# One recurrence scan of 2048 elements per key channel, and the bias-key weight kept by a maximum over an axis of one

**Profile.** The page is one execution under the profiler, slowest core; times in us unless marked ns, Lnnn a source line. Parts: engine busy times, 40 slices in busy tenths (PEclk is TensorE's granted clock), DMA queues, the critical chain, the costliest instruction groups (busy, mean ns, idle before and its releaser), DMA issues.

```text
span 1218.5 us, 21056 instructions
## 1 busy us (share of the span) xinstructions
PE 1115.8 (92%) x6736; PEld 854.8 (70%) x6736; DVE 920.1 (76%) x1974; ACT 652.9 (54%) x1616; POOL 335.6 (28%) x438
## 2 busy tenths in 40 slices
PE   6989778988879978988999999999899999999988
PEld 3445336655554433466899999997799999999868
DVE  6467956477873499658799999998778887788962
ACT  4443124376643221144777777775766666666771
POOL 2420000000004310001455555553334344334600
PEclk9999998999989989998999999999999999999999
DMA  6580120200021931212222212210001011020001
GB/s 223 65 109 34 52 78 9 78 36 1 2 70 29 122 136 50 72 45 91 74 68 63 69 60 69 66 38 23 22 28 31 26 34 30 17 69 5 6 1 35
DMA packets 45695, 65.10 MB, mean 53 GB/s; under 512 B 8258, under 2 KB 32324, under 8 KB 44996
## 3 DMA queue, kind: packets, MB, share of 16 engines
q1 hardware_dynamic: 45636, 64.34, 20.9%
HBM read 44.40 MB, written 9.44 MB: 44 GB/s over the span
## 4 chain that ended last, share of the span: by engine, by line
PE 52%; DVE 8%; ACT 2%; issue 2%; POOL 1%; SPq 0%; DMA 0%; DVEq 0%; ACTq 0%
PE bank L826 14%; PE bank L828 14%; PE bank L827 14%; PE bank L896 5%; DVE AR L1448 3%; PE bank L550 2%; DVE AR L1466 1%; PE bank L539 1%; PE bank L867 1%; DVE XNT L281 1%; POOL P L1885 0%; PE bank L305 0%; SPq L448 0%; DVE PB L1691 0%; DVE X L1667 0%
## 5 line engine op out<-in xcount | busy, mean ns | idle before, releaser
L1885 POOL TENSOR_TENSOR P<-P,RI 128x257 f32<-128x257 f32 x256 | 151.9, 616 | 261.2 <-DVE RI L1685 260.7
L1250 ACT ACTIVATE P<-bank,NM 128x257 f32<-128x257 f32 x256 | 119.5, 473 | 92.1 <-DVE NM L1674 89.8
L1822 POOL TENSOR_TENSOR AR<-AR 128x512 f32<-128x512 f32 x8 | 8.2, 1041 | 384.4 <-ACT AR L1037 384.4
L1674 DVE TENSOR_REDUCE NM<-bank 128x1 f32<-128x257 f32 x256 | 96.8, 416 | 4.5 <-PE bank L828 1.6
L539 PE MATMUL bank<-AR,WRK 128*128 128x512 f32 x208 | 96.4, 619 | 3.0 <-ACT AR L1076 2.8
L1679 DVE TENSOR_TENSOR PT3l<-bank,PT3h 128x512 fp32r<-128x512 f32 x128 | 86.4, 675 | 10.1 <-ACT PT3h L1240 10.1
L675 PE MATMUL bank<-AR,CONST 128*128 128x512 f32 x144 | 70.8, 640 | 21.4 <-DVE AR L1466 21.2
L1240 ACT CAST PT3h<-bank 128x512 fp32r<-128x512 f32 x128 | 76.1, 594 | 25.9 <-PE bank L896 25.0
L1667 DVE TENSOR_TENSOR X<-bank,X 128x512 f32<-128x512 f32 x128 | 86.7, 678 | 1.5 <-PE bank L867 1.5
L1448 DVE TENSOR_TENSOR_SCAN AR<-AR,S 128x256 f32<-128x256 f32 x128 | 84.0, 729 | 2.0 <-DVE AR L1466 0.5
L896 PE MATMUL bank<-CONST,P 128*128 128x128 f32 x512 | 77.5, 274 | 3.3 <-POOL P L1885 3.2
(11 more groups left out here) (208 smaller groups left out, 3318.2 us busy)
## 6 DMA issues: line engine op xcount, KB each, us to landing
AR<-AR SPq DMA_DIRECT2D x80, 128.0 KB, 6.5
keys<-AR SPq DMA_DIRECT2D x32, 256.0 KB, 2.0
WQK<-in_w SPq DMA_DIRECT2D x32, 256.0 KB, 2.7
KV<-keys SPq DMA_DIRECT2D x16, 512.0 KB, 3.3
KV<-in_w SPq DMA_DIRECT2D x2, 2048.0 KB, 8.0
WV<-in_wv SPq DMA_DIRECT2D x16, 256.0 KB, 2.6
WO<-in_w SPq DMA_DIRECT2D x32, 128.0 KB, 2.0
WRK<-in_wrk SPq DMA_DIRECT2D x1, 3200.0 KB, 12.3
```

The source lines that it names most:

```text
L1250: nc.scalar.activation(P3[:, s % 2, tt, 0:T + 1], banks[tt][:, 0:T + 1], ACT.Exp, bias=NM3[:, s % 2, tt:tt + 1], accum_out=RS3[:, s % 2, t ...
L1674: nc.vector.tensor_reduce(NM3[:, s % 2, tt:tt + 1], banks[tt][:, 0:T + 1], AX_X, ALU.max, negate=True).then_inc(s3_max, 1)
L1885: nc.gpsimd.tensor_tensor(P3[:, s % 2, tt, 0:T + 1], P3[:, s % 2, tt, 0:T + 1], RI3[:, s % 2, tt:tt + 1].to_broadcast([P, T + 1]), ALU.mul ...
```

**Starting point.**

| what | value |
|---|---|
| median of 3 runs | 1224.81 us |
| the profiled execution's own time, and its span | 1220.26 us, 1218.5 us |
| busy: PE, DVE, ACT, POOL | 92%, 76%, 54%, 28% of the span |
| first scan stage: first scan starts, last readout ends | 75.51 us, 167.57 us |
| second scan stage: first scan starts, last readout ends | 421.30 us, 505.40 us |
| one outer product or one readout (DVE, 2048 elements) | 2.29 us |
| eight 512-column matmuls in a row, as a rule, and after 4.95 us of idle time | 3.60 us, 5.14 us |
| PE busy in 700 to 800 us, 1000 to 1100 us (attentions) | 100.00 us, 100.00 us |
| DVE busy in the same | 90.61 us, 81.11 us |

**Reference program.**

```python
# recurrent layers L0 and L2: for each head, state s[k][d], k and d from 0 to 7
def step(s, rkvw):
    r_t, k_t, v_t, w_t = rkvw
    a = k_t[:, :, :, None] * v_t[:, :, None, :]
    out = jnp.einsum('bhk,bhkd->bhd', r_t, u * a + s)
    return (a + w_t[:, :, :, None] * s, out)
_, outs = jax.lax.scan(step, s0, xs)

# layer L3, twice: 256 keys and one bias key
kh = jnp.concatenate([kh, jnp.broadcast_to(bias_k, (b, 1, H, K))], axis=1)
vh = jnp.concatenate([vh, jnp.broadcast_to(bias_v, (b, 1, H, K))], axis=1)
weights = jax.nn.softmax(jnp.einsum('bqhk,bthk->bhqt', qh, kh) / scale, axis=-1)
ctx = jnp.einsum('bhqt,bthk->bqhk', weights, vh)
```

**Patch.**

- `scan(k)` becomes one scan over the 2048 elements of all 8 value channels. The data of each channel begin with the initial state, the outer product is shifted by one step, and the decay operand (WREP) is zero at the first element of each channel, so that the scan starts afresh there.
- ScalarE prepares the inputs of each scan (`scan_inputs`): the 8 initial states, and a repeated copy of the decay, 8 x 255 elements, in one buffer, which is written again once the scan before has ended.
- In the first recurrent layer the audio values follow the sum of step 0 on TensorE, and the audio keys that of step 1; the key parts of its steps are 0, 0, 3, 3, 3, 3, 2, 2 instead of 2 each. The coefficient sum is behind step 2 there.
- `keep_bias` is a maximum over an axis of one element instead of a multiplication by 1.0, stands behind `turned_low`, and has no wait of its own.

```diff
--- before.py
+++ after.py
@@ -41,8 +41,9 @@
 MOST_NEGATIVE = -3.0e38
 MIX = [1, 0, 2, 3, 4]
 QUARTERS = (0, 2, 1, 3)
-PER_STEP = 2
-KEYS_A = PER_STEP * S
+KEYS_A = 16
+KEY_STEPS = ((0, 0, 3, 3, 3, 3, 2, 2), (2,) * 8)
+COEF_AT = (2, 1)
 
 
 def build_program(nc, x_in, ctx_in, mask_in, prev_in, s0_in, const_in, wrk_in, vec_in, veca_in,
@@ -179,10 +180,11 @@
         DT = slot(13)[:, 0:NTOK]
         TH = fm(0)
         G2 = fm(13)
-        RK, T1, GB = fm(4), fm(3), fm(3)
+        RK, T1, GB = fm(4), fm(4), fm(3)
         AK = fm(1)
         MK = [fm(8), fm(0)]
-        SS = AR[:, 5 * 2048:5 * 2048 + 2056].rearrange("p (d t) -> p d t", d=S)
+        SS = fm(5)
+        WREP = fm(3)
         KST = AR[:, 5 * 2048 + 2064:5 * 2048 + 4112].rearrange("p (n t) -> p n t", n=4)
         KWR = AR[:, 14 * 2048 + 16:14 * 2048 + 16 + 2048].rearrange("p (n c d) -> p n c d", n=8, c=C)
         KRAW = KV1[:, 1, :].rearrange("p (r t) -> p r t", r=2)
@@ -194,6 +196,10 @@
         XNC = VM[:, 1, :, :]
 
         kd = nc.dram_tensor("keys_1", (H3, P, NTOK), F32, kind="Internal").ap()
+
+        def key_parts(li, k):
+            first = KEYS_A * li + sum(KEY_STEPS[li][:k])
+            return range(first, first + KEY_STEPS[li][k])
 
         banks = [stack.enter_context(nc.psum_tensor(f"bank{i}", [P, 512], F32)) for i in range(8)]
 
@@ -213,8 +219,8 @@
         proj_ready, proj_out, decay_e, gate_th, g_ready = (
             sem(n) for n in ("proj_ready", "proj_out", "decay_e", "gate_th", "g_ready"))
         moved = {n: sem(f"moved_{n}") for n in ("w", "k", "v", "r", "a0", "a1")}
-        coef_ru, coef_rk, coef_sum, coef_ready, bonus_ready, state0, outer_dve, scanned, read_out, summed = (
-            sem(n) for n in ("coef_ru", "coef_rk", "coef_sum", "coef_ready", "bonus_ready", "state0", "outer_dve",
+        coef_ru, coef_rk, coef_sum, coef_ready, bonus_ready, scan_in, outer_dve, scanned, read_out, summed = (
+            sem(n) for n in ("coef_ru", "coef_rk", "coef_sum", "coef_ready", "bonus_ready", "scan_in", "outer_dve",
                              "scanned", "read_out", "summed"))
         att_out, centered, squared, gvar, glog, ginv, gate_offset, gscaled, y_ready, wo_ready = (
             sem(n) for n in ("att_out", "centered", "squared", "gvar", "glog", "ginv", "gate_offset", "gscaled", "y_ready",
@@ -656,11 +662,6 @@
                     bias_products(0, 3)
                 if li == 0:
                     context_rows()
-                    pe.wait_ge(g_ready, 4)
-                    for pair in range(4):
-                        audio_values(pair)
-                    for q in range(4):
-                        audio_keys(q)
 
                 for n, k in enumerate((0, 1, 2, 3, 4, 5, "bonus", 6, 7)):
                     if k == "bonus":
@@ -669,6 +670,8 @@
                     else:
                         pe.wait_ge(read_out, 8 * li + k + 1)
                         src = MK[k % 2]
+                    if li == 0 and n == 0:
+                        pe.wait_ge(at_ready, 4)
                     for q in range(4):
                         if li == 1 and n == 0 and q == 3:
                             pe.wait_ge(waux_out, 1)
@@ -678,16 +681,22 @@
                     if k == 0:
                         pe.wait_ge(g_ready, 4 * (li + 1))
                         if li == 0:
-                            pe.wait_ge(k1_out, 4)
-                    if k != "bonus":
-                        for f in range(PER_STEP):
-                            key_part(KEYS_A * li + PER_STEP * k + f)
-                    if k == 1:
+                            for pair in range(4):
+                                audio_values(pair)
+                    if li == 0 and k == 1:
+                        for q in range(4):
+                            audio_keys(q)
+                    if li == 0 and k == 2:
+                        pe.wait_ge(k1_out, 4)
+                    if k == COEF_AT[li]:
                         pe.wait_ge(coef_rk, li + 1)
                         for kk in range(S):
                             last = nc.tensor.matmul(banks[4][:, 0:T], IDENT, RK[:, kk, :], start=(kk == 0),
                                                     stop=(kk == S - 1))
                         last.then_inc(coef_sum, 1)
+                    if k != "bonus":
+                        for n_ in key_parts(li, k):
+                            key_part(n_)
                 if li == 0:
                     pe.wait_ge(coef_ready, 1)
                 if li == 1:
@@ -1081,35 +1090,49 @@
                 for i, q in enumerate(QUARTERS):
                     act.wait_ge(proj_ready, 22 * li + 18 + i + 1)
                     take(q, TH, ACT.Tanh, scale=0.5).then_inc(gate_th, 1)
-                def first_state(k):
-                    nc.scalar.copy(SS[:, :, 0], S0[:, S * k:S * k + S]).then_inc(state0, 1)
-
+                def scan_inputs(k):
+
+                    if k == 0:
+                        act.wait_ge(mix_scaled, 20 * (li + 1))
+                        act.wait_ge(x5_ready, 20 * (li + 1))
+                        act.wait_ge(moved["w"], 128 * (li + 1))
+                    else:
+                        act.wait_ge(scanned, 8 * li + k)
+                    nc.scalar.copy(AK[:, :, 0], S0[:, S * k:S * k + S]).then_inc(scan_in, 1)
+                    nc.scalar.copy(WREP[:, :, 1:T], WS[:, k, 0:T - 1].unsqueeze(1).to_broadcast([P, S, T - 1])
+                                   ).then_inc(scan_in, 1)
+
+                def keys_out(k):
+                    for n in key_parts(li, k):
+                        key_out(n)
+
+                nc.scalar.activation(WREP[:, :, 0], EPSC[:, 0:1].to_broadcast([P, S]), ACT.Copy, scale=0.0)
+                scan_inputs(0)
                 if li == 0:
                     context_rows()
                 act.wait_ge(moved["k"], 128 * (li + 1))
                 act.wait_ge(moved["v"], 128 * (li + 1))
                 act.wait_ge(moved["r"], 128 * (li + 1))
-                first_state(0)
                 for k in range(S):
                     nc.scalar.activation(RK[:, k, :], RS[:, k, :], ACT.Copy,
                                          scale=VEC[:, li, UCOL + k:UCOL + k + 1]).then_inc(coef_ru, 1)
-                if li == 0:
-                    for pair in range(4):
-                        audio_values(pair)
-                    for q in range(4):
-                        audio_keys(q)
-                else:
+                scan_inputs(1)
+                if li == 1:
                     bias_rows(0, 3)
                 for k in range(1, S):
-                    act.wait_ge(read_out, 8 * li + k)
-                    first_state(k)
+                    if k + 1 < S:
+                        scan_inputs(k + 1)
+                    if li == 0 and k == 1:
+                        for pair in range(4):
+                            audio_values(pair)
+                    if li == 0 and k == 2:
+                        for q in range(4):
+                            audio_keys(q)
                     if k == 3:
                         act.wait_ge(coef_sum, li + 1)
                         nc.scalar.copy(CF[:, :], banks[4][:, 0:T]).then_inc(coef_ready, 1)
-                    for f in range(PER_STEP):
-                        key_out(KEYS_A * li + PER_STEP * (k - 1) + f)
-                for f in range(PER_STEP):
-                    key_out(KEYS_A * li + PER_STEP * (S - 1) + f)
+                    keys_out(k - 1)
+                keys_out(S - 1)
                 for q in range(2):
                     act.wait_ge(summed, 9 * (li + 1))
                     nc.scalar.copy(AS[:, 2 * q:2 * q + 2, :],
@@ -1444,10 +1467,9 @@
                                                        ALU.mult).then_inc(mix_scaled, 1)
 
                 def scan(k):
-                    for d in range(S):
-                        nc.vector.tensor_tensor_scan(SS[:, d, 1:T + 1], WS[:, k, :], AK[:, d, :],
-                                                     S0[:, S * k + d:S * k + d + 1], ALU.mult,
-                                                     ALU.add).then_inc(scanned, 1)
+                    dve.wait_ge(scan_in, 2 * (8 * li + k + 1))
+                    nc.vector.tensor_tensor_scan(slot(5), slot(3), slot(1), EPSC[:, 0:1], ALU.mult,
+                                                 ALU.add).then_inc(scanned, 1)
 
                 for name in "kv":
                     dve.wait_ge(moved[name], 128 * (li + 1))
@@ -1455,27 +1477,26 @@
                 dve.wait_ge(x5_ready, 20 * (li + 1))
 
                 def outer(k):
-                    nc.vector.tensor_tensor(AK, VS, KS[:, k, :].unsqueeze(1).to_broadcast([P, S, T]),
+                    nc.vector.tensor_tensor(AK[:, :, 1:T], VS[:, :, 0:T - 1],
+                                            KS[:, k, 0:T - 1].unsqueeze(1).to_broadcast([P, S, T - 1]),
                                             ALU.mult).then_inc(outer_dve, 1)
 
                 def readout(k):
```

(18 more changed lines are left out.)

**Estimate beforehand.** VectorE was taken to set the pace of the scan stages, TensorE to bound the first after the change. Gains of about 1 us, 4 us and under 1 us were summed to about 5 us: 1220 us, range 1213 to 1227 us.

**Effect.** New time over old: 0.9951, so close to no change.

The changed kernel takes 1218.38 us (median of 8 runs, 1216.57 to 1221.00), the kernel before beside it 1225.47 us (1221.95 to 1226.86): ratio 0.9951, 95% interval 0.9934 to 0.9967, so about 6 us faster; the two medians lie 7.1 us apart. The profiled execution took 1219.86 us, with a span of 1218.1 us. The eight runs of the changed kernel form two groups, four of 1216.6 to 1216.9 us and four of 1219.9 to 1221.0 us, and the profiled one belongs to the second.

A forecast was written before the change was run, and what follows sets the result against it.

The forecast's parts named there:

- The cost of one long scan: VectorE in both scan stages: one scan of 2048 elements costs about 4.4 us against 5.25, 0.85 us less per step.
- The 0.12 us fixed in each short scan: VectorE, scan stages: an estimate that about 0.12 us of each 656 ns scan does not depend on its length.
- The late start of scan 0: Both scan stages: scan 0 waits for ScalarE's gate evictions and 2 us decay copy, starting some 6 us later.
- The second layer: Second scan stage, 419 to 515 us: eight steps save 6.8 us, waiting for ScalarE takes 6.2; about 1 us gained.
- The first layer: First scan stage, 75 to 175 us: 9 us for VectorE, but 77 us of TensorE work becomes the bound; 4 us kept.
- The bias-key copy: VectorE in the attentions, 533 ns, 111 times: TensorE is busy without gaps, so only the ends gain, under 1 us.
- The strongest way to the other side: Scan stages: scan cost is all per element, nothing saved, late starts stay; about 1227 us, slower given 0.15.

**Why the prediction was right in the time and wrong in its reasons.**

The kernel became about 6 us faster (ratio 0.9951), where 5 us were forecast. The main cause is the new audio order, not the long scan: with the order alone, short scans and the old bias-key copy, the first scan stage takes 91.22 us instead of 98.26, and the kernel 1218.18 us against 1224.01 (ratio 0.9942). The new bias-key copy takes another 2.8 us from the two attentions. The long scan is a loss: put on top of the new order it lengthens the first stage from 91.22 to 94.74 us and the second from 90.26 to 90.99. The sum is -7.0 - 2.8 + 3.5 + 0.7 = -5.6 us. That the forecast sum came close is in part luck: the second layer came out 1.7 us worse than forecast and the bias-key copy some 2 us better.

- **The cost of one long scan (estimated 4.4 us): right.** It takes 4.48 us. The saving on VectorE is real, 0.77 us in each step. The 0.12 us fixed in each short scan, which the prediction only assumed, come out as 0.11: (5.25 - 4.48) / 7.
- **The late start of scan 0 (estimated some 6 us): right.** It started 5.12 and 5.96 us later than its outer product allowed, behind ScalarE's gate evictions and a copy of 1.89 us. This is the whole cost of the long scan: with eight short scans in step 0 alone, which need no such copy, the stages take 91.12 and 85.57 us instead of 94.74 and 90.99, 9.0 us less together. The kernel then takes 1204.65 us; 2.9 us of what it gains beyond the two stages lie between them, and the rest is not assigned.
- **The second layer (forecast 1 us gained): wrong, 0.7 us lost.** The prediction set VectorE's saving in eight steps (6.8 us) against the late start (6.2 us). On VectorE the stage did become shorter, 86.02 instead of 86.49 us from the start of the first outer product to the end of the last readout. But TensorE had time for its bonus sum and two key parts behind each of the last steps only as long as the steps were slow. Its last sum had started at the end of the last readout before (505.45 against 505.40 us); now it starts 1.34 us after it (503.68 against 502.34 us), behind two key parts. The failing step was to take VectorE as the bound of that stage after the change too. The size stands clear of noise: the three kernels with short scans have a second stage of 90.26 to 90.28 us, the four with long scans throughout one of 90.86 to 91.89. VectorE's last readout and TensorE's last sum in the kernel before, and TensorE's after:

```profile
503.11 2.29 DVE L1466 TENSOR_TENSOR AR<-AR 128x2048 f32<-128x2048 f32 x1
```

```profile
505.45 3.70 PE L675 MATMUL bank<-AR,CONST 128*128 128x512 f32 x8 [0.48 <-DVE AR L1466]
```

```profile
500.24 3.60 PE L602 MATMUL bank<-CTF,AR 128*128 128x512 f32 x8
503.68 3.60 PE L678 MATMUL bank<-AR,CONST 128*128 128x512 f32 x8
```

- **The first layer (forecast 4 us gained): the size was right, 3.5 us, the reasons half right.** The prediction found 9 us for VectorE and kept 4 of them, because some 77 us of TensorE's work now follow the first readout; the 4 was not worked out. With its own start of scan 0 (81.2 us) and scan (4.4 us), and the outer product, gate products and readout of the kernel before (2.3, 2.5 and 2.3 us), the first readout ends near 92.7 us; 77 us more end near 169.7, only 1.7 us ahead of the copy of the sums before (171.37 us). Measured, 75.8 us lie between the end of the first readout and the copy of the sums. That TensorE's work behind the first readout becomes the bound is shown: VectorE waits 9.90 us for it at the end, and TensorE itself only 1.39 us on the way. What follows was not drawn: under that bound the faster scans are worth next to nothing in this layer (91.12 us with short scans in step 0 alone, 91.22 with short scans throughout), and nearly all of the time by which the first readout comes later is lost. The gain of 7.0 us is that of removing VectorE's idle time of 8.26 us behind the evictions of the audio keys. With long scans and the old order that wait is back (10.20 us), the first stage takes 99.56 us and the kernel 1224.39 us.
- **The bias-key copy (forecast under 1 us): right in the place, wrong in the size, 2.8 us.** The prediction said that TensorE is busy without gaps, so that only the ends of the two attentions gain. The gaps do lie mainly there, but the term was too small: three kernels with the old copy take 266.4 to 266.5 us and 292.5 us for the attentions, five with the copy in its new place 264.5 to 265.2 and 291.0 to 291.2. TensorE's idle time in the last 25.0 us of the first attention fell from 1.38 to 0.54 us, and in the last 27.3 us of the second from 1.81 to 0.59 us (windows below, the kernel before and then after: busy us of PE, PEld, DVE, ACT, POOL, then the granted clock); the rest of the 1.3 and 1.5 us is not assigned to single waits.

```profile
817.50:842.49 24.99, 23.61 (x174) 20.72 (x173) 22.16 (x53) 17.50 (x50) 12.29 (x18) 1.00 0.11 32
...
1130.00:1157.30 27.30, 25.49 (x184) 22.16 (x182) 25.42 (x57) 19.79 (x54) 17.26 (x21) 1.00 0.02 6
```

```profile
813.83:838.82 24.99, 24.45 (x181) 21.65 (x179) 19.66 (x54) 18.22 (x52) 12.90 (x18) 1.00 0.12 33
...
1129.07:1156.37 27.30, 26.71 (x196) 23.66 (x195) 21.37 (x57) 21.12 (x58) 17.86 (x22) 1.00 0.02 6
```

What the copy waited for is in the kernel before, on VectorE and on GpSimd: a copy of two elements a partition takes 1.24 us and ends at 829.33 us, with GpSimd's instruction (829.31). This is no single case: 76 of the 128 copies take more than 0.3 us, and each of these ends within 0.05 us of an instruction of GpSimd.

```profile
828.09 1.24 DVE L1691 TENSOR_SCALAR PB<-P 128x2 f32<-128x2 f32 x1
```

```profile
828.01 1.30 POOL L1860 TENSOR_TENSOR WQKl<-WQK,WQKh 128x512 fp32r<-128x512 f32 x1 [0.49 <-ACT WQKh L990]
```

The Trainium skill, "SBUF — State Buffer", section "Who interferes with whom", has a rule for this: `tensor_scalar` can, where its operands allow it, enter a mode that contends with GpSimd for a port pair which whoever issues first keeps for the whole instruction, while the other stands still; `tensor_reduce` on trn2 never contends. The traces agree: as a maximum the copy takes 144 to 151 ns in all 128 instances, as a multiplication in the same new place up to 430 ns, in the old place up to 1244 ns. But for the attentions the place was what counted: with the multiplication in the new place they took 265.14 and 291.24 us, against 265.15 and 291.04 with the maximum. The maximum in the old place was not run, and the new place came together with the dropped wait for GpSimd.

The strongest way to the other side, "the scan's cost is all per element, nothing is saved", did not come: 2048 elements took 4.48 us, not the 5.25 us of eight short scans.

Open: the medians of the whole do not add up as the stages do. The long scans and the new order with the old bias-key copy, whose stages give 2.8 us, took 1218.30 us against 1224.01 (ratio 0.9950). The granted clock in the turn between the attentions is likely part of it: the turn takes 22.2 to 23.8 us in four profiled executions and about 26.6 us in four others; how often each kernel takes which was not measured. Within the new audio order, the shares of the key parts were not separated from the place of the audio work.

**What to carry to other kernels.**

Before a faster instruction is counted, ask which engine ends the stage once it is faster, and what the first of the new instructions must wait for: here an input that costs another engine 1.9 us made the first scan 5 to 6 us late, and using the old form in the first step alone shortened the two stages by 9.0 us (the kernel took 1204.65 us). Here one long idle time of the bounding engine, 8.26 us behind another engine's queue, was worth more than shaving each of its steps. An instruction on an engine that is "not the bottleneck" can still count at the ends of a stage, where the bottleneck has gaps: 2.8 us in the two attentions here.

**What the runs showed of the hardware.**

- A VectorE scan of 2048 fp32 elements a partition takes 4.48 us, one of 256 0.73 us (median): (4484 - 726) / 1792 is 2.10 ns for one element more, and some 0.19 us are fixed. In a row of eight the short scans overlap a little: they take 5.25 us together, 0.66 us each.
- ScalarE's copy of 2040 elements a partition from a broadcast row takes 1.89 us.
- After an idle time of 12.60 us TensorE's first eight 512-column matmuls took 5.29 us instead of 3.60; after 1.3 us they took 3.70. Over the whole turn between the attentions the mean granted clock was 0.81 in four profiled executions and 0.92 to 1.00 in four others (2.4 GHz throughout at 1.00; a mean below it has stretches at 1.2 GHz), and the turn took about 26.6 us or 22.2 to 23.8 us.
- 76 of 128 two-element `tensor_scalar` copies on VectorE took more than 0.3 us, up to 1.244 us, and each of the 76 ended within 0.05 us of an instruction of GpSimd; as `tensor_reduce` in another place all 128 took 144 to 151 ns.
